# Ternary weight pieces of an eight-core two-layer kernel: clip and 8-bit copy on GpSimd in place of one VectorE operation

**Profiler page.** The page is one execution under the profiler, slowest core; times in us unless marked ns, Lnnn a source line. Parts: engine busy times, 40 slices in busy tenths (PEclk is TensorE's granted clock), DMA queues, the critical chain, the costliest instruction groups (busy, mean ns, idle before and its releaser), DMA issues.

```text
span 2458.4 us, 37244 instructions; the slowest of 8 cores (2438.6 to 2458.4 us)
## 1 busy us (share of the span) xinstructions
PE 2057.0 (84%) x11254; PEld 994.4 (40%) x11460; DVE 1861.4 (76%) x3184; ACT 1607.9 (65%) x2462; POOL 1099.6 (45%) x1440
## 2 busy tenths in 40 slices
PE   5787655599999999999988699999994598888885
PEld 2343223244444444444443245555553243333432
DVE  6677758999999999999886568888874546566553
ACT  4666477565656565656885558888885476666664
POOL 4676710255556565655547521211101445555544
PEclk8998878899999999999999899999995899999997
DMA  9787676110101020211456364554466712222111
GB/s 300 234 302 259 230 251 222 73 52 35 69 35 69 35 78 34 79 35 69 161 187 239 142 129 104 111 109 110 77 147 136 165 69 86 101 93 76 66 44 77
DMA packets 155724, 300.50 MB, mean 122 GB/s; under 512 B 77534, under 2 KB 83678, under 8 KB 155532
## 3 DMA queue, kind: packets, MB, share of 16 engines
q1 hardware_dynamic: 144504, 276.07, 36.5%
q10 hardware_dynamic: 5044, 16.79, 1.8%
q0 software_dynamic: 5984, 5.24, 1.6%
HBM read 227.29 MB, written 75.50 MB: 123 GB/s over the span
## 4 chain that ended last, share of the span: by engine, by line
PE 43%; DVE 26%; issue 9%; ACT 8%; POOL 7%; DMA 5%; SPq 2%; ACTq 0%; DVEq 0%; POOLq 0%
PE c_psH L1325 10%; PE c_psO L1359 8%; PE b_psP L1882 6%; PE f_psO L2287 3%; DVE c_cv L1184 2%; PE b_psP L1890 2%; DVE c_mnb L1198 2%; PE f_psH L2306 2%; PE f_psQ L2319 2%; PE a_psY L776 2%; DVE c_mxb L1197 2%; DMA a_stin<-c_w1t 1%; DVE c_cv L1186 1%; DVE b_sm L1531 1%; DVE b_mx L1815 1%
## 5 line engine op out<-in xcount | busy, mean ns | idle before, releaser
L1325 PE MATMUL c_psH<-c_xqT,c_w 128*128 128x512 bf16 x1964 | 489.9, 390 | 91.4 <-DVE c_cv L1186 85.0
L1325 PEld LDWEIGHTS c_psH<-c_xqT,c_w 128*128 128x128 fp8e4 x2048 | 198.8, 100 | 338.3 <-issue 128.3
L1084 ACT ACTIVATE c_cv<-c_psH,c_cw 128x512 f32<-128x512 f32 x256 | 175.1, 684 | 197.6 <-PE c_psH L1325 197.2
L1359 PE MATMUL c_psO<-c_w,c_h2b 128*128 128x512 fp8e4 x1024 | 244.4, 384 | 15.6 <-DVE c_h2b L1220 12.2
L1359 PE MATMUL c_psO<-c_w,c_h2a 128*128 128x512 fp8e4 x1024 | 244.2, 383 | 0.0
L2119 ACT ACTIVATE f_hs<-f_psH,f_b 128x512 bf16<-128x512 f32 x256 | 168.0, 684 | 114.9 <-PE f_psH L2306 114.7
L1184 DVE SCALAR_TENSOR_TENSOR c_cv<-c_psH,c_cw,c_cv 128x510 f32<-128x510 f32 x256 | 189.0, 738 | 63.5 <-ACT c_cv L1084 62.4
L1770 ACT ACTIVATE b_pr<-b_psS,b_nb,b_scl 128x128 bf16<-128x128 f32 x512 | 192.8, 468 | 66.2 <-DVE b_nb L1821 65.5
L1882 PE MATMUL b_psP<-b_xqT,c_w 128*128 128x512 bf16 x965 | 225.5, 379 | 5.6 <-DVE b_xqT L1667 2.0
L1186 DVE SCALAR_TENSOR_TENSOR c_cv<-c_psH,c_cw,c_cv 128x510 f32<-128x510 f32 x256 | 191.6, 748 | 9.1
L1100 ACT ACTIVATE c_ur<-c_uf,cmagic 128x512 f16<-128x512 f32 x256 | 179.5, 711 | 25.3 <-DVE c_h2b L1220 11.9
(11 more groups left out here) (308 smaller groups left out, 4448.2 us busy)
## 6 DMA issues: line engine op xcount, KB each, us to landing
c_h2b<-c_w2t SPq DMA_DIRECT2D x58, 512.0 KB, 6.4
c_xs<-x SPq DMA_DIRECT2D x52, 512.0 KB, 4.3
c_xr<-x SPq DMA_DIRECT2D x32, 512.0 KB, 3.3
x<-c_xr SPq DMA_DIRECT2D x32, 512.0 KB, 2.6
c_h2a<-x SPq DMA_DIRECT2D x8, 2048.0 KB, 10.6
b_ctx<-b_cx SPq DMA_DIRECT2D x32, 512.0 KB, 3.8
c_h2a<-b_ctx SPq DMA_DIRECT2D x32, 512.0 KB, 4.7
a_xs<-x SPq DMA_DIRECT2D x24, 512.0 KB, 7.1
```

Of the source, the lines that this page charges most:

```text
L1325: ins = E.matmul(h[:], m.w1[:, c, 128 * i:128 * (i + 1)], m.cxqT[k % 2][:, c, :], start=(c == 0), stop=(c == 7))
L1359: ins = E.matmul(o[:, 512 * half:512 * (half + 1)], m.h2[k % 2][:, c, 128 * t:128 * (t + 1)], m.w2[:, c, 512 * half:512 * (half + 1)], sta ...
```

**Timings so far.**

| | before |
|---|---|
| time, median of 3 | 2460.55 us (2460.37 to 2464.55) |
| profiled execution | 2459.9 us, its span on the slowest core 2458.4 us |
| PE busy | 2057.0 us, 84% |
| DVE busy | 1861.4 us, 76% |
| ACT busy | 1607.9 us, 65% |
| POOL busy | 1099.6 us, 45% |
| 380 to 410 us: DVE, ACT, PE, POOL busy | 25.88, 24.42, 16.69, 0.34 us of 30 |
| 410 to 440 us: DVE, ACT, PE, POOL busy | 26.81, 19.31, 13.77, 0.34 us of 30 |

**Reference program.**

```python
def weight_quant(w):
    scale = 1.0 / jnp.clip(jnp.mean(jnp.abs(w)), 1e-05)
    return jnp.clip(jnp.round(w * scale), -1, 1) / scale
...
h = bit_linear(x, w1)                       # 1024 -> 4096
h = depthwise_conv1d(h.transpose(0, 2, 1), conv_w, conv_b)
h = jax.nn.silu(h.transpose(0, 2, 1))
return bit_linear(h, w2)                    # 4096 -> 1024
```

**Modification.** DVE no longer settles the pieces of `w2`. POOL does it at the head of each slot, in two operations: it clips the int16 values in place, and copies them to the 8-bit weight. The count that SP, ACT and PE wait for is now raised by POOL.

```diff
@@ ffn_vector
-        for c in w2_places(k, i):
-            if c == 26:
-                E.wait_ge(s.y_mm, NT)
-            settle_piece(E, m, s, W_FFN, m.w2_ring, lambda w, n: m.w2[:, n, :], c)
@@ ffn_gpsimd
+    def clip(j):
+        ints = integers(m.w2_ring[j % W_FFN.slots])
+        E.tensor_scalar(ints, ints, 1.0, -1.0, ALU.min, ALU.max)._wait_ge(
+            s.w_read, W_FFN.read(j)).then_inc(*own.step())
+        E.tensor_copy(m.w2[:, W_FFN.steps[j][2], :], ints, saturate=False)._wait_ge(*own.last()).then_inc(s.w_done, 1)
...
     for k, i in SLOTS:
+        for c in w2_places(k, i):
+            if c == 26:
+                E.wait_ge(s.y_mm, NT)
+                E.wait_ge(s.w_done, 32)
+            if W_FFN.steps[c][0] == "round":
+                clip(c)
         if (k, i) == (0, 6):
             edge_scales()
```

**Effect.** The edit cost 0.69% of the run time.

The changed kernel takes 2483.36 us in the median of 6 runs (2473.55 to 2619.34), the kernel before 2464.6 us in the 6 runs it now has (2460.37 to 2578.46). The upper ends and the two medians contain executions in which one die ran slower throughout, so the ratio, which leaves them out, decides: 1.0069 (95% interval 1.0043 to 1.0095). On 2460.55 us that is 17 us more (11 to 23).

What follows compares the result with a forecast made beforehand. The prediction took DVE, nearly full, and POOL's order to bound the rounding stage: 1.3 us of wait and 3.8 us of hindrance, together about 5 us a block, about 18 us over three and a half blocks; 2478 us, between 2461 and 2500.

Steps and rivals of the forecast that it cites:

- DVE's saving would become a wait for POOL: In a four-slot block, DVE's maxima and minima wait for POOL's edge copies behind six pieces; about 1.3 us lost.
- read as nearly full: Where pieces of the second ternary weight are rounded, DVE was called nearly full; the change takes 22 us from it.
- A piece was put at 2.3 us on POOL: Two POOL operations per piece with hand-over, estimated from a 1.12 us scalar operation; 74 us over 32 pieces.
- The hindrance: POOL's clip and copy slow about four of eight maxima and minima in a run by 0.96 us, 3.8 us.
- A block was to lose 5 us: Lost wait of about 1.3 us and slowed maxima and minima of 3.8 us, together, per block of four slots.
- three and a half blocks: The rounding stage, 379 to 456 us, loses about 18 us over them, in series with all that follows.
- The way to a faster kernel: Copy takes half the clip, DVE unhindered: piece 1.8 us, run about 2 us earlier, kernel about 2453 us; faster chance 0.10.

**Why the prediction was right.**

The prediction was 2478 us, 17.5 us above before; the measured ratio of 1.0069 makes about 17 us (11 to 23).

The main cause of the loss is that POOL's work on the pieces slows DVE's maxima and minima. They take 0.69 us with POOL idle and 1.41 to 1.54 us beside a POOL operation, and over window 0 the 30 of them went from 20.6 us to 31.7 us. The stage, from ACT's first rounding of a piece to the first SiLU of window 1, took 86.0 us before and 101.6 us in the changed kernel. With ACT writing the 8-bit weight itself in place of the rounding, so that neither DVE nor POOL worked on the pieces, it took 80.2 us. With POOL added to that, doing the same two operations per piece on scratch that the stage doesn't use, and DVE copying the edge columns itself so that it waited for nothing on POOL, it took 99.4 us. The Trainium skill, page "SBUF — State Buffer", section "Who interferes with whom", says that a VectorE instruction with two inputs in SBUF contends with a GpSimd instruction that reads SBUF, and that one with at most one SBUF input outside the two-port modes doesn't. The trace agrees: the maxima, with two inputs in SBUF, are slowed; the taps, with one of theirs in PSUM, take 0.75 us beside POOL and without it.

The second cause is the order on POOL. The copies of the edge columns stand behind the pieces, and DVE waited 1.5 us for them in the middle blocks of four slots and 2.4 us in the last. With only the edge copies moved from POOL to DVE, the stage fell from 101.6 to 95.8 us and the kernel's ratio to before from 1.0069 to 1.0035. Counted on DVE, the longer maxima and minima (11.1 us), the longer 16-bit copies and conversions (2.6 us) and the waits for edge columns (6.2 us) make 19.9 of the 21.4 us between 80.2 and 101.6.

Point by point:

- That DVE's saving would become a wait for POOL held: DVE ended its taps 12.9 us into a block and then waited 1.49 us. But DVE, read as nearly full, had less to gain than its busy time suggests. Its taps ended at 12.9 us before as well, because ACT set their pace (the last pair waited 0.58 us for it), and only the two settling operations behind them, 1.2 us a block, held up the run. With nobody settling the pieces the stage fell by only 5.8 us and the kernel by about 7.6 us, though 22 us of DVE's work were gone.
- A piece was put at 2.3 us on POOL, by which the run of maxima and minima was to begin 15.3 us into the block. In the undisturbed part of a block it was 2.1 us (two operations of 1.04 us and the gaps between), and 2.2 us on average. So the run began 14.4 us into the block; against the 14.0 us of before that is a loss of 0.4 us, not of 1.3 us. Set against the 12.8 us at which the run begins when nobody settles the pieces, the order costs about 1.5 us.
- The hindrance was put at 0.96 us for each of four operations in a run of eight, 3.8 us, taken from a maximum beside POOL multiplications. Four were slowed, and the run grew from 5.18 to 8.43 us, 3.25 us.
- A block was to lose 5 us and lost 3.6 us (21.57 to 25.16); three and a half blocks were to make 18 us for the stage, and it lost 15.6 us. The three whole blocks lost 10.8 us. The end of the stage, counted as half a block, lost 4.8 us: from the last of these blocks' edge work to the first SiLU of window 1 it took 28.0 us in the median of the cores instead of 23.2 us, with the longest wait (2.4 us) and four slowed operations in one place. That the total came so near is in part luck: each block was put too high and the end too low.
- The way to a faster kernel, a copy of half the clip's time and a DVE that isn't hindered, failed in both conditions: the copy took 1.04 us, as the clip did, and DVE was hindered. Even with no work on POOL or DVE for the pieces the run began only 1.2 us earlier, not 2 us.

**What to carry to other kernels.**

Before work is moved to GpSimd because it is idle, look at what VectorE does in those microseconds: operations with two SBUF inputs took twice their time here, and the 22 us that VectorE gave up were worth 5.8 us of the stage while the work on GpSimd cost 21.4 us. Ask also where the work that goes away stood: most of it here filled time in which VectorE had to wait for ScalarE anyway. And read what GpSimd has to do behind the new work in its order: moving the small copies that VectorE waited for off GpSimd took 5.8 us off the stage (placing them ahead of the pieces on GpSimd was not run). The amount counts: with one GpSimd operation for each piece instead of two (the clip left out), it kept up, and the kernel was as fast as before.

**What the runs showed that was not expected.**

- Two kinds of VectorE operations with one SBUF input, 16-bit data in SBUF at both ends, were slowed as well: the two copies that open the first run went from 0.42 to 1.28 and 1.25 us, and the float16 to bfloat16 step (0.49 us) took up to 1.30 us beside GpSimd. The copy from PSUM stayed at 0.68 us. In the kernel after, core 7:

```profile
391.03 1.30 DVE L1143 TENSOR_SCALAR c_xq<-c_zt,c_sm 128x1024 bf16<-128x1024 f16 x1 [2.39 <-ACT c_zt L1075]
...
394.59 1.28 DVE L1194 COPY c_mxb<-c_h2a 128x1024 bf16<-128x1024 bf16 x1 [0.82 <-POOL c_h2a L1439]
395.79 1.25 DVE L1195 COPY c_mnb<-c_h2a 128x1024 bf16<-128x1024 bf16 x1
```

- GpSimd pays too: its operations of 1.04 us took 1.37 to 1.47 us beside the maxima and minima, once both streams ran. Side by side, two of them (421.03 to 423.94 in the kernel after) and two of the maxima and minima (421.64 to 424.52) each took 2.9 us in all, where by themselves, one pair after the other, they would take 2.1 and 1.33 us. The same page of the Trainium skill, section "🔬 SBUF: two separate sides", calls the shared ports an exclusive lock held for a whole instruction. The trace agrees in part: each engine slowed the other nearly as if they took turns, but about 0.5 us of these 3.4 us ran at the same time.
- Taking the wait for the edge copies off VectorE didn't simply turn it into more hindrance: with the copies on VectorE itself, 6.2 us of waits went, and only 1.7 us of slower maxima and minima and 2.4 us of copies came in their place.
